# Turning the minus maximum on VectorE, and the second normalisation on ScalarE, in an eight-core transformer block

## The edit

The minus maximum is split before it is turned: VectorE writes the high and low parts beside each other in a 128 x 32 tile, transposes it as 32 x 32 squares, and four DMAs, one for each square, carry both rows; they were two DMAs before. TensorE has no part in it, and no bank of PSUM is used. The split stands right behind the minus maximum (pair 4) instead of behind pair 5. The inverse of the sums, in four pieces as before, has one piece at each of pairs 3 to 6 instead of two at pairs 3 and 4. The second normalisation is one activation on ScalarE with scale and bias, and VectorE prepares the bias for it. The rounded values keep their fp32 offset, are transposed as fp32 by TensorE, and the copy out of PSUM subtracts the offset, so ScalarE's pass to bf16 goes, in the third stage too. At the start, the second tile of x is loaded ahead of the constants, the square root's table is asked for by a first activation on one value, the halved bias is made in step 1, and the splitting of the weights is one piece a step from step 4 on instead of two.

```diff
-def quantise(act, g, xn, xq, sm, scale, rounded, t1, quantised):
+def quantise(act, g, xn, sm, scale, rounded):
     act.wait_ge(scale, N_SCALE * g + 5)
     act.activation(xn[:, g % 2, :], xn[:, g % 2, :], ACT.Identity, bias=ROUND,
                    scale=statistic(sm, g, 11)).then_inc(rounded, 1)
-    wait(act, t1, g - 1)
-    act.wait_ge(rounded, g + 1)
-    act.activation(xq[:, g % 2, :], xn[:, g % 2, :], ACT.Identity, bias=-ROUND).then_inc(quantised, 1)
-def transpose_xq(pe, g, xq, bank, id_bf, quantised, t1):
-    pe.wait_ge(quantised, g + 1)
+def transpose_rounded(pe, g, xn, bank, id_f, rounded, t1):
+    pe.wait_ge(rounded, g + 1)
     for c in range(KC):
-        mm = pe.transpose(bank[:, c * P:(c + 1) * P], xq[:, g % 2, c * P:(c + 1) * P], id_bf[:])
+        mm = pe.transpose(bank[:, c * P:(c + 1) * P], xn[:, g % 2, c * P:(c + 1) * P], id_f[:])
     mm.then_inc(t1, 1)
...
 def copy_xqT(act, g, bank, xqT, t1, ffn, xqT_done):
...
-    act.activation(xqT[:, g % 2], bank.rearrange("p (c q) -> p c q", c=KC),
-                   ACT.Copy).then_inc(xqT_done, 1)
+    act.activation(xqT[:, g % 2], bank.rearrange("p (c q) -> p c q", c=KC), ACT.Identity,
+                   bias=-ROUND).then_inc(xqT_done, 1)
...
-        return PIECES[2 * (t - 2):2 * (t - 1)] if t >= 2 else []
+        return PIECES[2 * (t - 2):2 * (t - 1)] if t in (2, 3) else PIECES[t:t + 1] if t >= 4 else []
...
         load_x(0)
+        load_x(1)
         sp.dma_start(id_f[:], d["identity"]).then_inc(small_loaded, 16)
...
-        load_x(1)
...
-        dve.wait_ge(small_loaded, 16 * 2)
-        dve.tensor_copy(id_bf[:], id_f[:]).then_inc(ready, 1)
-        dve.tensor_scalar(hb[:], hb[:], 0.5, None, ALU.mult).then_inc(ready, 1)
+        dve.memset(statistic(sm, STATS - 1, 31), 1.0).then_inc(root_ready, 1)
...
-                wait(dve, t2, gy)
-                dve.wait_ge(y_done, 2 * gy + 1)
-                dve.tensor_scalar(y[:], x_of(gy), statistic(sm, gy, 22), statistic(sm, gy, 24),
-                                  ALU.subtract, ALU.mult).then_inc(y_done, 1)
+                dve.wait_ge(y_scaled, 2 * gy + 1)
+                dve.tensor_scalar(statistic(sm, gy, 25), statistic(sm, gy, 22), statistic(sm, gy, 24), -1.0,
+                                  ALU.mult, ALU.mult).then_inc(y_scaled, 1)
...
+        act.wait_ge(root_ready, 1)
+        act.activation(statistic(sm, STATS - 1, 30), statistic(sm, STATS - 1, 31), ACT.Sqrt).then_inc(root_ready, 1)
...
+            g = tile(t, Y)
+            if g is not None:
+                wait(act, t2, g)
+                act.wait_ge(y_scaled, 2 * g + 2)
+                act.activation(y[:], x_of(g), ACT.Identity, bias=statistic(sm, g, 25),
+                               scale=statistic(sm, g, 24)).then_inc(y_done, 1)
...
-    TURN_PAIR, TILE_SUM_PAIR, SUM_PAIR, COPY_PAIR = 5, 1, 2, 3
-    INVERT_PAIRS, PIECES = (3, 4), 4
+    TILE_SUM_PAIR, SUM_PAIR, COPY_PAIR = 1, 2, 3
+    INVERT_PAIRS = (3, 4, 5, 6)
...
         def load_max_rows(h):
-            sp.wait_ge(m_split, 2 * (h + 1))
-            for n, m in enumerate((m_hi, m_lo)):
-                sp.dma_start(qa[h % U][ROWS + n:ROWS + n + 1, :].bitcast(F32), m[:].bitcast(F32)).then_inc(m_row, 16)
+            sp.wait_ge(m_split, N_SPLIT * (h + 1))
+            rows = qa[h % U][ROWS:ROWS + 2, :].bitcast(F32).rearrange("n (r q) -> n r q", r=NQ)
+            for b in range(P // SQUARE):
+                part = slice(b * SQUARE, (b + 1) * SQUARE)
+                sp.dma_start(rows[:, :, part], m_turned[b * SQUARE:b * SQUARE + 2 * NQ, :]).then_inc(m_row, 16)
...
         def split_minus_max(h):
+            hi, lo = m_parts[:, 0:NQ].bitcast(F32R), m_parts[:, NQ:2 * NQ].bitcast(F32R)
+            wait(dve, nm_done, h)
+            dve.tensor_copy(hi, nm[:, h % 2, :]).then_inc(m_split, 1)
+            dve.wait_ge(m_split, N_SPLIT * h + 1)
+            dve.tensor_tensor(lo, nm[:, h % 2, :], hi, ALU.subtract).then_inc(m_split, 1)
             wait(dve, m_row, 16 * N_ROWS * h)
-            dve.wait_ge(turned, h + 1)
-            dve.tensor_copy(m_hi[:], p_turned).then_inc(m_split, 1)
-            dve.wait_ge(m_split, 2 * h + 1)
-            dve.tensor_tensor(m_lo[:], p_turned, m_hi[:], ALU.subtract).then_inc(m_split, 1)
+            dve.wait_ge(m_split, N_SPLIT * h + 2)
+            dve.transpose(m_turned[:], m_parts[:]).then_inc(m_split, 1)
...
-                if j == TURN_PAIR + 1 and h + 1 < H:
-                    split_minus_max(h + 1)
...
-                    if h > 0 and j in INVERT_PAIRS:
-                        invert_piece(h - 1, kt - 2 * INVERT_PAIRS[0])
+                    if h > 0 and j in INVERT_PAIRS and kt == 2 * j:
+                        invert_piece(h - 1, INVERT_PAIRS.index(j))
                 if j == MAX_PAIR and h + 1 < H:
                     minus_max(h + 1)
+                    split_minus_max(h + 1)
...
-            if r == FREED_BY_SPLIT:
-                pe.wait_ge(m_split, 2 * h)
-            if h == 1 and r == 0:
-                pe.wait_ge(m_split, 2)
...
-        def turn_minus_max(h):
-            if h > 0 and h + 1 < H:
-                pe.wait_ge(a_used, SLOTS * h + FREED_BY_SPLIT - 1)
-            wait(pe, nm_done, h)
-            pe.transpose(p_turned, nm[:, h % 2, :], id_f[:]).then_inc(turned, 1)
```

More of the change, by code:

```diff
@@ L68, in deviation, with normalise_and_scale @@
     act.activation(statistic(sm, g, 7), statistic(sm, g, 7), ACT.Sqrt, bias=LN_EPS).then_inc(std, 1)
-def normalise_and_scale(dve, g, src, xn, sm, scale, std, quantised, between):
+def normalise_and_scale(dve, g, src, xn, sm, scale, std, t1, between):
     s = lambda c: statistic(sm, g, c)
@@ L77, in normalise_and_scale @@
     between[0]()
-    wait(dve, quantised, g - 1)
+    wait(dve, t1, g - 1)
     dve.wait_ge(scale, N_SCALE * g + 1)
@@ L134 @@
 ROWS = 3 * HD
+SQUARE = 32
 NQ = OWN // P
@@ L227, in feed_forward_and_projections @@
     T, S, M = memory(nc, ctx, "p1_")
-    wf, ws, hb, id_bf, id_f, x1_all, v_all = (keep[n] for n in ("wf", "ws", "hb", "id_bf", "id_f", "x1", "v"))
+    wf, ws, hb, id_f, x1_all, v_all = (keep[n] for n in ("wf", "ws", "hb", "id_f", "x1", "v"))
     wqk_hi, wqk_lo, first_rows, mx, nm = (keep[n] for n in ("wqk_hi", "wqk_lo", "first_rows", "mx", "nm"))
@@ L236, in feed_forward_and_projections @@
     xn = T("x_normed", [P, 2, E], F32)
-    xq = T("x_quantised", [P, 2, E], BF16)
     xqT = T("x_quantised_T", [P, 2, KC, P], BF16)
@@ L250, in feed_forward_and_projections @@
     w_int = v_all[:, 0, :].bitcast(I8).rearrange("p (c n) -> p c n", c=KC)
-    p_tq = M("ps_xqT", [P, 2, 2, E], BF16)
+    p_tq = M("ps_xqT", [P, 2, E], F32)
     p_f = M("ps_ffn_then_scores", [P, 2, E], F32)
@@ L264, in feed_forward_and_projections @@
     stat1, scale1, std1 = S("norm1_statistics"), S("norm1_scale_step"), S("std1_done")
-    rounded, quantised, resid = S("rounded"), S("quantised"), S("residual_ready")
+    rounded, resid, root_ready = S("rounded"), S("residual_ready"), S("root_of_one_ready")
     t1, xqT_done, ffn, ffn_scaled = S("xq_transposed"), S("xqT_copied"), S("ffn_done"), S("ffn_scaled")
-    x1_done, n2, std2, y_done, t2 = S("x1_done"), S("norm2_statistics"), S("std2_done"), S("y_step"), S("y_transposed")
+    x1_done, n2, std2, y_scaled, y_done, t2 = (S("x1_done"), S("norm2_statistics"), S("std2_done"), S("y_scale_step"),
+                                               S("y_done"), S("y_transposed"))
     hi_done, lo_done = S("yT_hi_done"), S("yT_lo_done")
@@ L297, in scores_bank @@
     def scores_bank(n):
-        return p_f[:] if n % 2 == 0 else p_tq[:].rearrange("p b s e -> p b (s e)").bitcast(F32)
+        return p_f[:] if n % 2 == 0 else p_tq[:]
     def rotations_of(tiles):
@@ L356, in _ @@
                 stored(rotations_of(range(N3)))
-                sp.wait_ge(y_done, 2 * N1)
+                sp.wait_ge(y_done, N1)
                 load_q_rows(sp, d, 0, first_rows[0][0], rows_loaded[0])
@@ L399, in evacuate_v @@
                 dve.wait_ge(bias_loaded, 16 * 2)
-                dve.wait_ge(ready, 3)
+                dve.wait_ge(ready, 2)
             if g % KC == 0:
@@ L438, in _ @@
             if gs is not None:
-                normalise_and_scale(dve, gs, x_of(gs), xn, sm, scale1, std1, quantised,
+                normalise_and_scale(dve, gs, x_of(gs), xn, sm, scale1, std1, t1,
                                     (statistics1, products, aggregate1_statistics2, low_parts))
@@ L445, in _ @@
                 dve.wait_ge(std2, gy + 1)
-                dve.reciprocal(statistic(sm, gy, 24), statistic(sm, gy, 23)).then_inc(y_done, 1)
+                dve.reciprocal(statistic(sm, gy, 24), statistic(sm, gy, 23)).then_inc(y_scaled, 1)
             if g2 is not None:
@@ L461, in _ @@
                     evacuate_v(g)
-            if t == 2:
+            if t == 1:
+                dve.wait_ge(small_loaded, 16 * 2)
+                dve.tensor_scalar(hb[:], hb[:], 0.5, None, ALU.mult).then_inc(ready, 1)
                 dve.wait_ge(ffn_loaded, 16 * 2)
```

(52 more changed lines are left out.)

## The computation

```python
def ffn(x2d, weight_q, weight_scale):          # int8 rows, one scale a row
    x_scale = max(abs(x2d).max(-1), 1e-6) / 127
    x_q = clip(round(x2d / x_scale), -128, 127)
    return (x_q @ weight_q.T) * x_scale * weight_scale + bias

x = x + 0.5 * ffn(layernorm(x))                # x: (4, 2048, 512) fp32
h = layernorm(x)
q, k, v = h @ Wq.T + bq, h @ Wk.T + bk, h @ Wv.T + bv      # 16 heads of 32
q, k = rope(q), rope(k)
x = x + softmax(q @ k.T / sqrt(32)) @ v @ Wo.T + bo
x = x + 0.5 * ffn(layernorm(x))
```

## The kernel as it stood

| what | us |
|---|---|
| time, median of 3 runs (lowest to highest) | 711.33 (710.59 to 711.8) |
| the profiled execution's own time | 712.2 |
| its span on the slowest core (all cores 706.5 to 710.7) | 710.7 |
| PE busy (TensorE) | 641.8 (90%) |
| DVE busy (VectorE) | 516.1 (73%) |
| ACT busy (ScalarE) | 377.2 (53%) |
| POOL busy (GpSimd) | 524.3 (74%) |
| PE busy from 220 to 260 us, and 260 to 300 us, in the attention stage | 38.8 and 39.5 of 40 |
| PE busy from 60 to 120 us, in the first stage | 59.8 of 60 |
| granted TensorE clock, 180 to 200, 200 to 220, 220 to 620 us | 0.83, 0.66, 1.00 |
| granted TensorE clock, 660 to 680, 680 to 711 us | 0.83, 0.63 |
| transposes of y (4 a tile): before 60 us, in all | 20, 64 |

### One profiled run, no edit

One profiled execution on the slowest core, in us unless ns is written; L12 is line 12 of the kernel. 1 busy time (PEld: TensorE's weight loads), 2 busy tenths in 40 slices (PEclk: granted clock), 3 DMA queues, 4 the chain that ended last, 5 costly groups with the idle time before them and its releaser, 6 DMA issues. The chain is left out here.

```text
span 710.7 us, 15569 instructions; the slowest of 8 cores (706.5 to 710.7 us)
## 1 busy us (share of the span) xinstructions
PE 641.8 (90%) x4687; PEld 397.3 (56%) x4696; DVE 516.1 (73%) x734; ACT 377.2 (53%) x707; POOL 524.3 (74%) x279
## 2 busy tenths in 40 slices
PE   0589999899799999999999999999999999999874
PEld 0257776678555655655555556556555555555641
DVE  3998789857767687687686776876876868547675
ACT  2663334211036665666666666666666667765333
POOL 1984778855779779788797797797987977921245
PEclk9999999999959999999999999999999999999875
DMA  8900224462660212303303213023032000000011
GB/s 240 307 20 0 100 104 151 167 216 89 184 160 6 67 29 49 75 2 76 75 4 75 47 31 75 8 70 75 3 76 68 10 8 11 1 9 10 0 46 74
DMA packets 23696, 50.11 MB, mean 71 GB/s; under 512 B 4064, under 2 KB 6880, under 8 KB 22176
## 3 DMA queue, kind: packets, MB, share of 16 engines
q1 hardware_dynamic: 23616, 49.11, 24.6%
HBM read 31.79 MB, written 14.68 MB: 65 GB/s over the span
## 5 line engine op out<-in xcount | busy, mean ns | idle before, releaser
L183 DVE TENSOR_REDUCE maxima<-banks 128x1 f32<-128x1024 f32 x240 | 282.7, 1210 | 108.0 <-PE banks L172 107.7
L864 ACT ACTIVATE p_exponentials<-banks 128x512 f32<-128x512 f32 x512 | 277.5, 595 | 148.2 <-PE banks L929 147.7
L898 POOL TENSOR_TENSOR p_exp_sums<-p_exp_sums,p_exponentials 128x1024 f32<-128x1024 f32 x120 | 281.7, 2385 | 1.6 <-ACT p_exponentials L864 0.9
L937 PE MATMUL banks<-p_exponentials,v 128*32 128x256 f32 x2048 | 137.7, 387 | 0.0
L898 POOL TENSOR_TENSOR p_exp_sums<-p_exponentials 128x1024 f32<-128x1024 f32 x30 | 70.8, 2384 | 56.9 <-ACT p_exponentials L864 56.9
L937 PEld LDWEIGHTS banks<-p_exponentials,v 128*32 128x32 f32 x2048 | 53.7, 109 | 68.2 <-issue 46.3
L929 PE MATMUL banks<-rows_of_head 98*128 98x512 f32 x256 | 89.0, 429 | 0.0
L929 PE MATMUL banks<-p_q_rows,p_k_rows 98*128 98x512 f32 x256 | 87.3, 422 | 1.8 <-ACT p_exponentials L864 1.8
L172 PE MATMUL banks<-p_k_rows,p_q_rows 96*128 96x512 f32 x256 | 72.1, 399 | 4.6 <-DVE p_minus_max_lo L776 4.6
L172 PE MATMUL banks<-rows_of_head 96*128 96x512 f32 x224 | 68.3, 424 | 5.4 <-DVE p_minus_max_lo L776 4.2
L929 PEld LDWEIGHTS banks<-p_q_rows,p_k_rows 98*128 98x128 f32 x256 | 43.2, 188 | 32.6 <-issue 27.4
(11 more groups left out here) (130 smaller groups left out, 815.8 us busy)
## 6 DMA issues: line engine op xcount, KB each, us to landing
p_k_rows<-scratch_k SPq DMA_DIRECT2D x24, 256.0 KB, 4.6
rows_of_head<-scratch_k SPq DMA_DIRECT2D x21, 256.0 KB, 4.4
scratch_k<-p_rotated_hi SPq DMA_DIRECT2D x8, 512.0 KB, 3.5
scratch_k<-p_rotated_then_lo SPq DMA_DIRECT2D x8, 512.0 KB, 3.4
p_cos_sin_cos<-in_rope SPq DMA_DIRECT2D x4, 768.0 KB, 9.2
rows_of_head<-scratch_q SPq DMA_DIRECT2D x24, 128.0 KB, 4.7
p_q_rows<-scratch_q SPq DMA_DIRECT2D x24, 128.0 KB, 4.8
x<-in_x SPq DMA_DIRECT2D x8, 256.0 KB, 12.1
```

Of the source, the lines that this page charges most:

```text
L183: dve.tensor_reduce(mx[:, h % 2, r // 2, r % 2:r % 2 + 1], scores, AX.XY, ALU.max).then_inc(used, 1)
L864: act.activation(ex[:, kt % RING, c * 512:(c + 1) * 512], p_b[:, half % E_BANKS, :], ACT.Exp, scale=SCALE).then_inc(exp_done, 1)
L898: pool.tensor_tensor(dst, first, ex[:, k % RING, :], ALU.add).then_inc(added, 1)
L937: mm = pe.matmul(p_o[c * HD:(c + 1) * HD, :], v_all[:, kt, h * HD:(h + 1) * HD], ex[:, kt % RING, c * QC:(c + 1) * QC], start=(kt == 0), s ...
```

## On the chip

Slower: a run takes 22.8% more time than it did.

The changed kernel takes 872.77 us (median of 4 runs, 872.52 to 873.53), where the kernel before took 710.96 us in the same comparison: a ratio of 1.2276, 95% interval 1.2255 to 1.2297. The prediction was 696 us, with a range of 688 to 706.

A forecast was written before the change was run, and what follows sets the result against it. Attention was taken as TensorE-bound, the first stage as VectorE-bound from 20 to 60 us, TensorE later. Terms 8 + 1 + 5.4 + 1.3 = 15.7 us off gave 696 us, 688 to 706 in 8 of 10 cases.

The forecast's parts named there:

- "VectorE has room" for the split: Attention: VectorE can turn and split minus maximum out of SBUF, its inverses being spread over four pairs instead of two.
- the strongest way to be slower: Attention: late row loads or spread inverses, about 1 us in 15 heads, or longer clock fall; 714 us; slower 0.07.
- 8 us off in attention, and 1 at its entry: Attention: TensorE's wait for the split (7.8 us over 14 heads) and its transposes go, 8 us; stage entry 1 us more.
- 5.4 us off in the first stage: First stage: VectorE relief before 60 us 4.3 off, shorter y-row waits 3 off, dearer fp32 transposes 1.9 added.
- 1.3 us off at the end: Tail: the pass to bf16, twice bare on the chain that ended last at 0.64 us each, goes; 1.3 us shorter.

## Looking back

### Why the prediction was wrong

**The main cause.** The changed kernel took 872.8 us where the one before took 711.0. The change splits the minus maximum from SBUF to SBUF on VectorE, in the middle of attention, while GpSimd adds up the exponentials. VectorE's cast, which before read PSUM and took 0.27 us beside the same adds, then stands for 9.1 us (median; 136.9 us over 16 casts) until GpSimd has no add left. That this is the cause was shown from both sides: one such cast of 128 x 8 a head added to the kernel before, with nothing else changed, made 903.0 us out of 711.6 (887.4 out of some 708 on core 4 alone), each cast taking 9.5 us; and with GpSimd's adds cut to 8 columns, which leaves out most of the sums of exponentials, the changed kernel took 703.0 us, with the cast as it was, now at 0.17 us. With the split written as reductions that read one SBUF tile each, nothing left out, it took 703.8 us.

**How a blocked instruction stopped four engines.** Each engine runs in program order. The maxima behind the cast wait on VectorE; TensorE waits for a bank of scores to come free, 8.3 us in most heads; ScalarE has no scores, and so GpSimd gets no new exponentials. Only when its adds have run dry does the cast go through. The time of a pause is therefore the work that GpSimd has in store, four adds of 2.3 us, and not a property of the cast.

**The account.** On the slowest cores attention grew from 470.5 to 639.6 us, by 169.1 us or 11.3 us for each of 15 heads. Within it TensorE stood still for 132.7 us instead of 14.2, 118.5 us more. Its waits tell the same: 122.6 us for VectorE's maxima and 6.7 us once for the rows of the last head have come, the old 8.7 us for the split and 1.2 us for maxima are gone, 119.4 us in all. The other 50.6 us are busy time, 506.9 us instead of 456.3: the granted clock fell to the lower level, 0.50 of full, in each pause in which TensorE did nothing, and came back only 5.5 to 11.5 us after the work did (core 2). The price of a pause is thus about 7.9 us of standing still and 3.4 us more of busy time at the lower clock.

**Step: "VectorE has room" for the split.** The prediction moved the split to VectorE at no price, since that engine's inverses are spread out. This step failed. It counted VectorE's busy time and not what its instruction needs besides its own engine. The trace of the kernel before had a hint: in the first stage VectorE's subtract-and-multiply of the second normalisation, one shape of 128 x 512, was recorded at 851 ns on average for eight tiles and 1370 ns for the eight others, from 0.53 to 2.51 us, and it ended 0.28 us after a GpSimd instruction each of the nine times that it took 0.75 us or more. The prediction used 0.85 us as the price of the instruction and did not ask why it had two. The Trainium skill, page "SBUF — State Buffer", section "Who interferes with whom", tells which forms share a pair of ports with GpSimd: a copy, a cast or a tensor_scalar in a two-port mode, and an instruction with two SBUF inputs against a GpSimd instruction that reads SBUF, while tensor_reduce on trn2 does not. All four agree with the runs here: the cast 9.1 us, the tensor_scalar 10.1 us, the subtraction of two SBUF tiles 8.8 us, and the reduction 0.16 us at the same place. The same page of the Trainium skill has the one that comes second blocked until the first instruction finishes. By that, as an estimate, a cast would have cost at most one add, 2.4 us in this trace; the traces show it passed over by the add under way and three more behind it, and the measurement decides.

**Step: the strongest way to be slower.** It named late row loads, spread inverses or the clock at the change of stage, at about 1 us a head and 714 us in all. None of them was the cause. With the split in reductions the four row loads and the spread inverses were in place, and attention was 2.1 us shorter than before. Late rows did show once in the changed kernel, 6.7 us ahead of the last head, but as a consequence of the blocked cast. At the change of stage the clock was low for about as long as before (granted 0.83 and 0.66 in 180 to 200 and 200 to 220 us before, 0.62 and 0.87 after); the clock that cost time fell in attention, behind the pauses.

**Step: 8 us off in attention, and 1 at its entry.** The prediction read TensorE as 97 to 98 percent busy in attention (it is 97 to 99) and took off its one regular wait. The 8 us for that wait would have been missed even without the block. TensorE's wait for the old split, 7.8 us over 14 heads, did go, but with the split in reductions it waited 8.2 us, 13 times, for the maxima instead. The minus maximum, the split and the transpose, with their waits, hold VectorE for about 1.1 us of pair 4 (298.1 to 299.2 us in the profile of that run), and an inverse follows in the next pair. The wait was moved from one VectorE instruction to another. The reductions, being four instructions instead of two, make it somewhat longer: in the same stretch, with the cast and the subtraction unblocked by short adds, it was 6.6 us. Either way most of the 7.8 us is given back. At the entry of the stage the waits for VectorE fell from 2.1 to 1.0 us, about the 1 us forecast. Attention gained 2.1 us of the 9, of which 1.3 us are less busy time of TensorE.

**Step: 5.4 us off in the first stage.** The size came out, and the mechanism in part. The step took 4.3 us off for VectorE's relief before 60 us and 3 us for TensorE's shorter wait for the rows of the second normalisation (y) after it, and added 1.9 us for dearer transposes. VectorE was relieved between 40 and 60 us (16.6 busy of 20 on one core and 17.8 on another, from 19.8), and TensorE's wait for the y rows fell from 8.6 to 3.5 us in all and from 6.0 to 1.7 us after 60 us, more than the half that was allowed. But between 20 and 40 us TensorE gained too (13.8 us busy with the split in reductions, from 11.3, both on core 4) with VectorE as busy as before (18.4 both times), and the earlier loads and the spread splitting of the weights fall into the same stretch; which part of the change gave what was not tried. The price of the fp32 transposes was set too low: by the y transposes, 294 ns, where they took 329 ns, 12.4 us in all instead of 7.5. On core 4 the first stage ended 6.0 to 6.3 us earlier.

**Step: 1.3 us off at the end.** The bf16 pass is gone from the chain, 0.64 us each time, but the four transposes behind it take 1.10 us on the chain where they took 0.60, so 0.5 of the 0.64 us is given back each time, and the chain leaves 0.3 us of the 1.3. The stages bear out no more: over the cores the third stage took 45.7 to 46.8 us before and 45.3 to 46.9 us after, and core 4 took 46.8 us both times. With the split in reductions core 4 took 46.3 us and five others 43.0 to 46.5 us; that spread between cores is as wide as what is looked for, so they don't size the term.

### What to carry to other kernels

Before VectorE is given an instruction that works from SBUF to SBUF while GpSimd is busy, look in the trace for the same form beside GpSimd: two durations of one shape, the long ones ending at a GpSimd instruction's end, are the sign that it needs something that GpSimd holds. Keep such an instruction out of the order that feeds TensorE, or write it as a form that the trace shows free (here a reduction, or with one input in PSUM), or put it where GpSimd is idle. And when a wait is to be removed, ask which instruction of the same engine stands next in line: here 7.8 us of waiting for the split became 8.2 us of waiting for the maxima behind it.

### What the runs showed of the hardware

- The block outlasts an instruction. Beside chained adds of 2.3 to 2.4 us a VectorE instruction was passed over until GpSimd ran dry, whether it had 8 columns (9.5 us) or 512 (10.1 us); GpSimd began each next add some 30 to 55 ns ahead of the recorded end of the last. In the first stage the same 128 x 512 form never lost more than one turn, up to 2.5 us in all. In only three of those cases did another GpSimd instruction follow at once; there VectorE got its turn, and the GpSimd instruction was longer instead (1.46 to 1.47 us for 1.27). What makes the two stages differ was not tried and is open.
- The form decides. In the same place and beside the same adds the reduction took 0.16 us, the transpose of 32 x 32 squares 0.21 us, the reciprocal of 128 x 64 0.54 us, a cast out of PSUM, one pair later, 0.27 us; the cast out of SBUF, the tensor_scalar and the subtraction of two SBUF tiles took 8.8 to 10.1 us.
- Each of TensorE's 15 pauses in the changed kernel (6.7 to 9.3 us, mostly 8.3) was followed by 5.5 to 11.5 us at 0.50 of its clock; the kernel before kept 1.00 from 220 us to the end of attention.
